# Absorbed queries straight from their products, latents along the partitions; only the rotary parts are turned

### What does this kernel compute?

```python
h = _layernorm(x) * (1 + ca) + sa                        # x is 1024 x 256; 16 heads
q = rmsnorm(h @ wq_a.T, q_a_ln_w) @ wq_b.T               # cq has 192 latents
q_nope, q_pe = (q[..., :128], q[..., 128:])              # q_pe: 64 rotary columns per head
ckv = h @ wkv_a.T
kv = rmsnorm(ckv[..., :64], kv_a_ln_w)
q_pe, k_pe = apply_rope(q_pe), apply_rope(ckv[..., 64:])
q_abs = jnp.einsum('bhsd,hdc->bhsc', q_nope, q_absorb)   # 64 latents per head
scores = (q_abs . kv + q_pe . k_pe) * SCALE
attn = softmax(where(causal, scores, min))
x = x + ga * ((attn @ kv) @ out_absorb @ wo.T)
h = _layernorm(x) * (1 + cb) + sb
x = x + gb * experts(h)                                  # 8 experts, top 2 by gate logits
```

### Which lines change?

The square of cq comes earlier on ScalarE; VectorE multiplies `cq` by its norm factor, and its two transposes move behind `key_projections(1)`. The products with `a_1`, `a_2` swap their operands: the folded weights are the stationary ones, the result has two heads' latents along the 128 partitions, one pair of heads per 128 columns, made by pairs of 64-wide products. The rotary parts are turned two heads at a time (8 transposes, not 16). Eight evictions of 64 partitions x 256 replace four of 128 x 512 and the two scaled ones. On TensorE the order becomes: half of the absorbed products, both groups of rotary turns, the other half, the gate, `turn_keys(1)`. VectorE's second half of `k_t` stands between its two absorbed evictions, and `choose_queries(0)` behind both.

```diff
@@ -218,7 +217,7 @@
         V2_BANKS, GA_BANK, GB_BANK = (4, 5, 5, 5), 4, 0
         ACC_BANK, OUT_BANK = 4, 5
         H2_BANKS, LG_BANK = (1, 6), 7
-        QT_BANKS = (7, 3)
+        QT_BANKS, ABS_BANKS = (2, 7), (5, 3)
         T_BANKS = (6, 7)
         Y_BANKS = (0, 1)
         HI_DVE = 4
...
@@ -249,8 +248,14 @@
         def upper_made(e):
             return (hi_dve, 1) if e == HI_DVE else (hi_done, e + (e < HI_DVE))
 
-        def turned(j):
-            return (qt_dve if j % 2 else qt_act), j // 2 + 1
+        def even(g):
+            return slice(8 * g, 8 * g + 8, 2)
+
+        def odd(g):
+            return slice(8 * g + 1, 8 * g + 8, 2)
+
+        def by_pair(bank, rows):
+            return ps[rows, bank, :].rearrange("p (n b q) -> p n b q", n=4, b=2)
 
         def half(t, g):
             return t[:, 8 * g:8 * g + 8, :]
...
@@ -327,21 +332,20 @@
             act.activation(b_row[:], ps[:, BIAS_BANK, 0:CIN], ACT.Copy).then_inc(brow_done, 1)
             take_turned(0)
             take_turned(1)
-
+            act.wait_ge(cq_done, 2)
+            act.activation(sq_q, cq[:, 0:QL], ACT.Square, accum_out=ssq[:, SQ:SQ + 1]).then_inc(sq_done, 1)
+
+            def key_squares(g):
+                for t in range(4 * g, 4 * g + 4):
+                    act.wait_ge(ck_done, t + 1)
+                    act.activation(sq_k[:, t], ck[:, t, ROPE:CKV], ACT.Square, accum_out=ssq[:, t:t + 1]).then_inc(sq_done, 1)
+
+            take_turned(2)
+            take_turned(3)
             act.wait_ge(qs_done, 3)
             act.wait_ge(cqt_mm, 1)
             act.activation(cq_t1[:], ps[:, CQT_BANK, 0:P], ACT.Copy, scale=q_s[:, 0:1]).then_inc(cqt_done, 1)
             act.activation(cq_t2[:], ps[:, CQT_BANK, P:2 * P], ACT.Copy, scale=q_s[:, 1:2]).then_inc(cqt_done, 1)
-            act.wait_ge(cq_done, 2)
-            act.activation(sq_q, cq[:, 0:QL], ACT.Square, accum_out=ssq[:, SQ:SQ + 1]).then_inc(sq_done, 1)
-
-            def key_squares(g):
-                for t in range(4 * g, 4 * g + 4):
-                    act.wait_ge(ck_done, t + 1)
-                    act.activation(sq_k[:, t], ck[:, t, ROPE:CKV], ACT.Square, accum_out=ssq[:, t:t + 1]).then_inc(sq_done, 1)
-
-            take_turned(2)
-            take_turned(3)
             take_a1(0)
             key_squares(0)
             act.wait_ge(ld["mask"], 16)
...
@@ -349,21 +353,22 @@
             key_squares(1)
             take_a1(1)
 
-            def absorbed(g):
-                act.wait_ge(qp_mm, 3 + g)
-                act.wait_ge(sq_done, NT + 1)
-                act.wait_ge(rms_done, 1)
-                act.activation(q_pairs[:, :, g, ROPE:DH], ps[:, A2_BANK + g, :].rearrange("p (n c) -> p n c", c=KVL), ACT.Copy,
-                               scale=rms[:, SQ:SQ + 1]).then_inc(qabs_done, 1)
-
-            def take_queries(j):
-                act.wait_ge(qt_mm, j + 1)
-                act.activation(q_t[:, :, 4 * j:4 * j + 4, :].rearrange("p b h q -> p h b q"),
-                               ps[:, QT_BANKS[j % 2], :].rearrange("p (h b q) -> p h b q", h=4, b=2),
+            def rotary_even(g):
+                act.wait_ge(qt_mm, g + 1)
+                act.activation(q_t[0:ROPE, :, even(g)].rearrange("p b n q -> p n b q"), by_pair(QT_BANKS[g], slice(0, ROPE)),
                                ACT.Copy).then_inc(qt_act, 1)
 
+            def absorbed_even(g):
+                act.wait_ge(qabs_mm, g + 1)
+                act.activation(q_t[ROPE:DH, :, even(g)].rearrange("p b n q -> p n b q"), by_pair(ABS_BANKS[g], slice(0, KVL)),
+                               ACT.Copy).then_inc(qt_act, 1)
+
+            def queries_turned(j):
+                act.wait_ge(qt_act, 3 + j // 2)
+                act.wait_ge(qt_dve, 3 + j // 2)
+
             def own_part(j):
-                act.wait_ge(*turned(j))
+                queries_turned(j)
                 heads = slice(4 * j, 4 * j + 4)
                 for i in range(NE):
                     act.activation(q_e[:, i, heads], q_t[:, 0, heads], ACT.Copy,
...
@@ -378,14 +383,14 @@
                 act.activation(v2[:, 2 * b:2 * b + 2].rearrange("p a d -> p (a d)"), ps[:, V2_BANKS[b], :], ACT.Copy,
                                scale=v_col).then_inc(v2_done, 1)
 
-            absorbed(0)
-            absorbed(1)
+            rotary_even(0)
+            rotary_even(1)
+            absorbed_even(0)
             take_keys()
+            absorbed_even(1)
+            own_part(0)
             act.wait_ge(ga_mm, 1)
             act.activation(ga[:], ps[:, GA_BANK, 0:HID], ACT.Copy).then_inc(ga_done, 1)
-            take_queries(0)
-            own_part(0)
-            take_queries(2)
 
             def exps(p):
                 if p == 4:
...
@@ -556,6 +561,8 @@
             dve.tensor_scalar(ms[:, SQ:SQ + 1], ssq[:, SQ:SQ + 1], 1.0 / QL, RMS_EPS, ALU.mult, ALU.add).then_inc(ms_done, 1)
             dve.wait_ge(ld["xk1"], 16)
             statistics([4, 5, 6, 7], 5)
+            dve.wait_ge(rms_done, 1)
+            dve.tensor_scalar(cq[:], cq[:], rms[:, SQ:SQ + 1], None, ALU.mult).then_inc(cqn_done, 1)
 
             def key_tokens(g):
                 dve.wait_ge(ck_mm, g + 1)
...
@@ -587,12 +594,10 @@
 
             def rotary_products(g):
                 dve.wait_ge(qp_mm, g + 1)
-                dve.wait_ge(rms_done, 1)
                 src = ps[:, ROT_BANKS[g], :].rearrange("p (n d) -> p n d", d=HR)
                 for i, dst in enumerate((rope_c, rope_n)):
-                    dve.scalar_tensor_tensor(half(dst, g).rearrange("p h (s d) -> p (h s) d", d=HR), src, rms[:, SQ:SQ + 1],
-                                             rope_s[:, i, SQ].unsqueeze(1).to_broadcast([P, 16, HR]), ALU.mult,
-                                             ALU.mult).then_inc(qrot_done, 1)
+                    dve.tensor_tensor(half(dst, g).rearrange("p h (s d) -> p (h s) d", d=HR), src,
+                                      rope_s[:, i, SQ].unsqueeze(1).to_broadcast([P, 16, HR]), ALU.mult).then_inc(qrot_done, 1)
 
             key_tokens(0)
             take_a2(0)
...
@@ -613,12 +618,17 @@
             c, n = half(rope_c, 1), half(rope_n, 1)
             dve.wait_ge(qrot_done, 4)
             dve.wait_ge(sq_done, NT + 1)
-            dve.tensor_tensor(half(q_tok, 1)[:, :, HR:ROPE], c[:, :, HR:ROPE], n[:, :, 0:HR], ALU.add).then_inc(qpe_dve, 1)
-
-            def take_queries(j):
-                dve.wait_ge(qt_mm, j + 1)
-                dve.tensor_copy(q_t[:, :, 4 * j:4 * j + 4, :].rearrange("p b h q -> p h b q"),
-                                ps[:, QT_BANKS[j % 2], :].rearrange("p (h b q) -> p h b q", h=4, b=2)).then_inc(qt_dve, 1)
+            dve.tensor_tensor(half(q_pe, 1)[:, :, HR:ROPE], c[:, :, HR:ROPE], n[:, :, 0:HR], ALU.add).then_inc(qpe_dve, 1)
+
+            def rotary_odd(g):
+                dve.wait_ge(qt_mm, g + 1)
+                dve.tensor_copy(q_t[0:ROPE, :, odd(g)].rearrange("p b n q -> p n b q"),
+                                by_pair(QT_BANKS[g], slice(ROPE, P))).then_inc(qt_dve, 1)
+
+            def absorbed_odd(g):
+                dve.wait_ge(qabs_mm, g + 1)
+                dve.tensor_copy(q_t[ROPE:DH, :, odd(g)].rearrange("p b n q -> p n b q"),
+                                by_pair(ABS_BANKS[g], slice(KVL, P))).then_inc(qt_dve, 1)
 
             def choose_queries(j):
                 heads = slice(4 * j, 4 * j + 4)
...
@@ -687,12 +697,14 @@
                     src = s_last[1]
                 dve.tensor_reduce(neg_max[:, 4 * g:4 * g + 4, NM - 1], src, AX.X, ALU.max, negate=True).then_inc(lmax_done, 1)
 
-            take_queries(1)
+            rotary_odd(0)
+            rotary_odd(1)
+            absorbed_odd(0)
 
             dve.wait_ge(kt_mm, 2)
             dve.tensor_scalar(k_t[:, BANK:2 * BANK], ps[:, 1, :], k_col, None, ALU.mult).then_inc(kt_dve, 1)
+            absorbed_odd(1)
             choose_queries(0)
-            take_queries(3)
             max_last(0)
             max_first(0)
             max_rest(0)
...
@@ -806,7 +818,7 @@
 
             def rotary_sums(g):
                 pool.wait_ge(qrot_done, 2 * g + 2)
-                c, n, dst = half(rope_c, g), half(rope_n, g), half(q_tok, g)
+                c, n, dst = half(rope_c, g), half(rope_n, g), half(q_pe, g)
                 pool.tensor_tensor(dst[:, :, 0:HR], c[:, :, 0:HR], n[:, :, HR:ROPE], ALU.subtract).then_inc(qpe_done, 1)
                 if g == 0:
                     pool.tensor_tensor(dst[:, :, HR:ROPE], c[:, :, HR:ROPE], n[:, :, 0:HR], ALU.add).then_inc(qpe_done, 1)
...
@@ -1004,15 +1016,15 @@
 
             turn_tokens(0)
             turn_tokens(1)
-            pe.wait_ge(cq_done, 2)
-            pe.transpose(ps[:, CQT_BANK, 0:P], cq[:, 0:P], ident)
-            pe.transpose(ps[:, CQT_BANK, P:2 * P], cq[:, P:], ident).then_inc(cqt_mm, 1)
             pe.wait_ge(brow_done, 1)
             pe.wait_ge(wc_done, 4)
             key_projections(0)
             turn_tokens(2)
             turn_tokens(3)
```

(61 more changed lines are left out.)

### What does the profiler show before the change?

How to read it: one execution, slowest core, us unless ns; L and a number is a source line. 1 busy time by engine, 2 the same in 40 slices (tenths; PEclk the granted TensorE clock), 3 DMA queues, 4 the chain that set the end, 5 groups by cost and what they waited for, 6 DMA issues and landing times.

```text
span 112.2 us, 2462 instructions; the slowest of 8 cores (108.5 to 112.2 us)
## 1 busy us (share of the span) xinstructions
PE 104.0 (93%) x902; PEld 87.2 (78%) x902; DVE 72.5 (65%) x210; ACT 63.8 (57%) x159; POOL 61.1 (54%) x54
## 2 busy tenths in 40 slices
PE   6819999999989999998999999999999999999990
PEld 6819889856447968785899998998988988688990
DVE  0011569449867799998869978775654378724471
ACT  4106145264269569695996969695698231236530
POOL 0000205808393079992684056749699697997420
PEclk9995999999999999999999999999999999999999
DMA  2899999999999999981000000000000000000001
GB/s 40 212 267 296 323 300 251 397 346 345 324 324 340 321 346 334 357 337 57 0 0 6 0 0 6 0 0 3 6 0 0 3 0 0 0 6 0 3 0 47
DMA packets 3772, 15.69 MB, mean 140 GB/s; under 512 B 560, under 2 KB 1072, under 8 KB 3504
## 3 DMA queue, kind: packets, MB, share of 16 engines
q1 hardware_dynamic: 3472, 15.44, 42.5%
q10 hardware_dynamic: 288, 0.10, 0.4%
HBM read 15.40 MB, written 0.13 MB: 138 GB/s over the span
## 4 chain that ended last, share of the span: by engine, by line
PE 72%; DVE 14%; DMA 6%; issue 3%; ACT 2%; DVEq 0%; ACTq 0%
DMA small<-in_small 6%; PE ps L1263 6%; PE ps L1164 5%; PE ps L1285 5%; PE ps L1088 5%; PE ps L1158 5%; PE ps L994 4%; PE ps L1190 3%; PE ps L1000 3%; PE ps L934 3%; PE ps L1126 3%; PE ps L1106 3%; PE ps L952 3%; PE ps L1115 2%; PE ps L1136 2%
## 5 line engine op out<-in xcount | busy, mean ns | idle before, releaser
L878 POOL TENSOR_TENSOR lo_first<-w_first,w_hi 128x1536 fp32r<-128x1536 f32 x4 | 13.8, 3454 | 10.2 <-ACT w_hi L418 10.2
L800 POOL TENSOR_TENSOR rstd<-var_e,half_neg 128x4 f32<-128x4 f32 (+1 forms) x3 | 2.6, 869 | 17.4 <-DVE var_e L535 17.4
L398 ACT ACTIVATE probs<-ps,neg_use 128x128 f32<-128x128 f32 x32 | 8.9, 359 | 1.0 <-DVE neg_use L652 1.0
L928 PE MATMUL ps<-warm_mat 128*128 128x128 f32 x44 | 7.8, 338 | 1.0 <-DVE k_tok L505 1.0
L928 PEld LDWEIGHTS ps<-warm_mat 128*128 128x128 f32 x44 | 7.3, 253 | 1.2 <-DVE k_tok L505 1.0
L488 ACT ACTIVATE act_hi<-ps 128x256 fp32r<-128x256 f32 x8 | 3.1, 385 | 8.9 <-PE ps L1272 8.9
L1158 PEld LDWEIGHTS ps<-v_either,probs_t 128*128 128x128 f32 x48 | 6.4, 189 | 1.3 <-issue 0.8
L774 DVE TENSOR_TENSOR act_lo<-ps,act_hi 128x256 fp32r<-128x256 f32 x8 | 3.4, 425 | 6.2 <-ACT act_hi L488 5.8
L1164 PE MATMUL ps<-k_tok,probs_t 128*64 128x65 f32 x192 | 7.4, 226 | 0.0
L408 ACT ACTIVATE probs_t<-ps 128x512 f32<-128x512 f32 x8 | 4.8, 605 | 4.1 <-PE ps L1126 4.1
L1164 PEld LDWEIGHTS ps<-k_tok,probs_t 128*64 128x64 f32 x192 | 6.2, 137 | 1.0
(11 more groups left out here) (220 smaller groups left out, 304.1 us busy)
## 6 DMA issues: line engine op xcount, KB each, us to landing
w_first<-in_w_exp SPq DMA_DIRECT2D x4, 768.0 KB, 26.5
wo<-in_wo SPq DMA_DIRECT2D x1, 2048.0 KB, 25.1
wqn<-in_wqn SPq DMA_DIRECT2D x2, 768.0 KB, 14.8
wqn<-in_w_exp SPq DMA_DIRECT2D x2, 768.0 KB, 24.2
x_tok<-in_xk SPq DMA_DIRECT2D x2, 512.0 KB, 10.7
wmod_b<-in_wmod_b SPq DMA_DIRECT2D x1, 1024.0 KB, 18.4
x_t<-in_w_exp SPq DMA_DIRECT2D x1, 768.0 KB, 24.7
x_tok<-in_w_exp SPq DMA_DIRECT2D x1, 768.0 KB, 26.5
```

What stands on the lines that cost most here:

```text
L398: act.activation(probs[:, p % 2, u * P:(u + 1) * P], sx(p % 2)[:, u * P:(u + 1) * P], ACT.Exp, bias=bias[:, u:u + 1]).then_inc(exp_x, 1)
L878: pool.tensor_tensor(w_parts[e][1][:, :, parts], w_exp[e][:, :, parts], w_parts[e][0][:, :, parts].bitcast(F32), ALU.subtract).then_inc(lo ...
L928: pe.matmul(ps[:, bank, 0:P], warm_mat[:], warm_mat[:], start=True, stop=True)
```

### What were the times without the change?

| What | Value |
|---|---|
| Median of three runs | 113.34 us |
| The profiled execution's own time | 113.95 us |
| Its span on the slowest core | 112.2 us (cores 108.5 to 112.2) |
| TensorE (PE) busy | 104.0 us, 93% |
| VectorE (DVE), ScalarE (ACT), GpSimd (POOL) busy | 72.5, 63.8, 61.1 us |
| Chain that ended last | PE 72%, DVE 14%, DMA 6% |
| Stretch 24 to 36 us: PE, DVE, ACT, POOL busy | 11.51, 9.64, 7.29, 7.03 us of 12.00 |
| First score product (`scores_own(0)`) on PE | starts at 35.57 us |
| First `neg_max` of `max_first(0)` on DVE | starts at 38.91 us |

### Did it help?

Change in run time: +4.0%.

The kernel after takes 117.99 us (median of four runs, 117.36 to 119.97), the one before 113.36 us in the same comparison: ratio 1.0396 with a 95% interval of 1.0343 to 1.0448. That is about 4.6 us slower, outside the predicted range. The longest of the four, 119.97 us, was a slow run (two cores had a mean granted clock of 0.933 and 0.959), and slow runs are not in the ratios.

The account below looks back on a forecast made before the run. TensorE's in-order list sets when scores begin and q_e is ready; VectorE's chain carries delay to the end. First maximum near 41.0 instead of 38.91, 2.1 us late, taken as 1.8, gave 115.1 us, range 113.8 to 116.1.

Parts of the forecast that it names:

- the price of the new products: TensorE's 32 absorbed products, at the output fold's 64-wide rate: about 2.0 us a half, 4.0 in all against 3.1.
- the stretch from the first score product to the first row maximum: Scores from about 37.7, then second keys, absorbed eviction and choose_queries(0); q_e near 40.1, first maximum near 41.0.
- The rotary sums come too late for the new place of the turns, and TensorE idles 2.3 us.: First half ends near 30.7, GpSimd's sums at 32.66 and 33.57: TensorE idles some 2.0 us, then 0.3 between turn groups.
- VectorE takes the second keys only then, then an absorbed eviction of 0.4 us and `choose_queries(0)`.: On VectorE once scores can begin: keys 0.74 us, eviction about 0.4, choose_queries(0) 1.27; q_e ready near 40.1.
- Nothing is counted for the part ahead of the products.: Before the first absorbed product: the forecast gave no added time, starting the first half near 28.7.
- Lighter evictions and slack win some back, so 1.8 us and not 2.1.: After a first maximum 2.1 us late, lighter evictions and TensorE slack up to 50 us reduce the loss to 1.8.

### Why the direction was right and the size wrong

The kernel became slower, 117.99 against 113.36 us, as forecast, but by 4.6 us and not by 1.8: the forecast was 115.1 us with a range of 113.8 to 116.1. The step that failed is the price of the new products, about 2.0 us for a half: a half took 2.94 us, because their shape alternates. A second step was too short as well: the stretch from the first score product to the first row maximum, reckoned at 3.3 us, took 4.26.

**The main cause.** The first row maximum, from which VectorE's chain runs to the end, begins 3.8 us later counted from the eviction of cq (27.09 us after it, before 23.27). 0.22 us of it is lost ahead of the absorbed products, 3.6 us behind them: the stretch from the first absorbed product to the first maximum grew from 10.23 to 13.83 us. Two properties of the change make it, and each was taken away alone. With the order of the lists altered alone (both halves of the products first, then the gate, the turns and the second keys, and evictions to match) the stretch was 11.69 us. With, on top of that, the products of each half grouped by shape (128-row ones, then 64-row ones) it was 9.90 us and the kernel took 113.69 us, ratio 1.0033 (0.9994 to 1.0072). So the order costs 2.14 us and the alternating shapes 1.79 us once the order is mended (grouping alone, in the order of the change, gave 12.92 us, 0.91 less, since half of the gain goes into a wait), and what is left of the change is as good as the kernel before.

**Point by point.**

- *The rotary sums come too late for the new place of the turns, and TensorE idles 2.3 us.* Right in kind. The idle time was 0.98 us (0.76 and 0.22), mostly because the products ahead of it took longer: once grouped, they ended 0.89 us sooner and the first wait grew to 1.63 us. The sums themselves came from GpSimd about as forecast: laid over the old timeline at the first product (0.81 us later), the first half's are ready at 32.39 us, forecast 32.66.
- *The 32 new products run at the rate of the output fold's 64-wide ones, about 2.0 us for a half.* This step was mis-sized: a half took 2.94 us. Missing was the price of going from a 128-row to a 64-row shape and back, 0.148 us a time, seven times in a half. The number is worked out from halves of 2.94 us with seven changes and 2.05 us with one; with three changes it foretold 2.35 us, and 2.34 were measured. Each half is followed by one more change, to the shape of what comes next. Counted so (eight, four and two changes), the three halves lie on one line: 0.22 us for a pair and 0.15 for a change. So the grouped half's 2.05 us, close to the forecast 2.0, still holds two changes, and its pairs without them are a little cheaper than the output fold's rate (1.88 us for 8 products of 256 columns, 0.235 for 256); the agreement of the sum is partly luck. That the price isn't a wait for the sum just written in the same place was shown by alternating shapes on places three to five pairs apart: the stretch stayed at 11.69 us. With the shape the moving operand changes too, from one tile of cq to the other. The kernel after shows such a change at one shape for nothing: three full-width products with q_e took 0.67 us up to the next one, with q_t (40.83 to 41.50), 0.22 each. And it shows the price where the shape changes on the way out of other work: four transposes of shape `128*128` took 0.58 us up to a `128*64` product (32.51 to 33.09) and 0.44 us up to a `128*128` one (37.00 to 37.44), with no wait marked at either. The output fold, from which the rate was taken, keeps one shape, `128*64`, so its row had no such price in it. In the order of the change the first half's excess was hidden in the wait for GpSimd, so of 2 x 0.94 us too little only about 0.6 reached the first score product (38.25 us on the old timeline, forecast 37.7).
- *VectorE takes the second keys only then, then an absorbed eviction of 0.4 us and `choose_queries(0)`.* Right as a chain, too short. The eviction took 0.69 us: it has 64 partitions x 512 values, and that costs VectorE what 128 x 512 do. The stretch from the first score product to the first maximum was reckoned at 3.3 us and took 4.26: 0.3 us from this eviction, 0.2 us until the turned keys could be taken, and 0.35 us between q_e and the first maximum (1.26 us, reckoned 0.9). With only that eviction moved ahead of the keys, the stretch from product to maximum fell from 13.83 to 13.16 us.
- *Nothing is counted for the part ahead of the products.* It lost 0.22 us. Before, two transposes of cq stood between the tokens' turns and the keys' products, where TensorE now has 0.34 us of waiting for ScalarE's x_t; they are now done where nothing hides them. This is read from the two timelines; it was not run alone.
- *Lighter evictions and slack win some back, so 1.8 us and not 2.1.* Wrong: from the first maximum to the last VectorE instruction the kernel takes 70.5 us, before 70.7. No more than 0.2 us comes back there, and the evictions are not lighter.

Together, 0.55 us up to the first score product, 0.95 us from there to the first maximum, 0.2 us ahead of the products and 0.15 us of slack that did not come back are some 1.9 of the 2.9 us by which the forecast was short. The other 1.0 us is open.

TensorEngine Tiling (Array Packing) of the Trainium skill, section Key Properties, states that "Changing tiling mode (not just tile) drains the TensorE". The runs agree in that each change has a price, 0.148 us between `128*64` and `64*64`; that it is a drain is the page's word, no trace shows it. The same page of the Trainium skill, section Theoretical Speedup, puts a factor of up to two on a dimension of 64 or less. Here a pair of 64-wide products took 0.26 us when grouped and, by the line above, 0.22 without any change, while one full-width product of 128 columns takes 0.22 us: the pair costs what one full-width product does, close to that factor.

**What stays open.** Up to the last VectorE instruction the traces show 3.65 us more, counted from the eviction of cq; the medians differ by 4.6 us. Part of this can be followed. The two profiled executions took 113.95 and 117.36 us, 3.41 us apart. On the slowest core after, cq was evicted 1.03 us earlier than on the slowest one before, and from the last VectorE instruction to the end it took 3.4 us instead of 2.6: the store of `out` landed after 2.5 us there (2.7 on one more core), after 1.7 us on the six others and on all cores before. The rest lies between executions: the profiled one before is 0.6 us above its median, the one after 0.6 us below. What makes these two differences is open. Two things that move the slowest core by as much were seen and not tried alone. The cores' loads land at different times (cq is evicted between 11.8 and 15.6 us before, between 11.1 and 15.2 after); with the order altered alone the slowest core of the profile evicted cq only at 16.43 us (14.61 in the kernel after), which covers most of the stretch's gain of 2.14 us, and by the medians that kernel won only 1.0 us. And the granted clock fell to its lower level on half the cores when the products alone were grouped, as told in the last section.

In the profile of the kernel before, two cores have a mean granted clock of 0.985; on both the clock was low only between 7 and 12 us, ahead of all stretches that were compared. From the first turn to the first maximum such a core and one at full clock both take 5.75 us.

### What carries over to other kernels?

Price a product from a row of the same shape in the same neighbourhood: when products of different numbers of rows alternate, count the changes, and group them by shape, if need be with one open sum for the whole bank (only the bank's first products start it, only the last close it). When work moves earlier in one engine's list, ask when its inputs are ready, not only how long it takes, and look at what the other engines have placed behind the last thing that it now delays. The evictions here cost by the values along a partition and not by the number of partitions (0.69 us on VectorE for 64 x 512 and for 128 x 512), so splitting one into partition halves makes two of the full price.

### What did the runs show of the hardware that was not expected?

A change of the product's shape between `128*64` and `64*64` costs 0.148 us in TensorE's time: halves of 16 products took 2.94, 2.34 and 2.05 us with seven, three and one of them, and 2.94 us also when neighbouring pairs wrote to different places. Evictions of 64 partitions x 512 values took 0.69 us on VectorE and 0.59 us on ScalarE; before, those of 128 x 512 took 0.69 and 0.60 us.

With the products grouped by shape and nothing else altered, TensorE waited 1.6 to 1.9 us for the rotary sums, and on four of the eight cores its granted clock then fell from 1.00 to 0.50, the level of 1.2 GHz, for about 3.4 us: the second half of the products took 3.54 us on one of them instead of 2.05. On the four other cores the wait was as long and the clock stayed at 1.00.
